# The soft mixture's third layer as three hi/lo products, with its weights split expert by expert

**Profiler page.** How to read it: one execution, slowest core, us unless ns; L and a number is a source line. 1 busy time by engine, 2 the same in 40 slices (tenths; PEclk the granted TensorE clock), 3 DMA queues, 4 the chain that set the end, 5 groups by cost and what they waited for, 6 DMA issues and landing times. The chain is left out here.

```text
span 4861.2 us, 75650 instructions
## 1 busy us (share of the span) xinstructions
PE 4086.2 (84%) x28448; PEld 3588.4 (74%) x28448; DVE 3639.4 (75%) x3292; ACT 2819.7 (58%) x4362; POOL 3051.4 (63%) x1453
## 2 busy tenths in 40 slices
PE   8878988988888988988988888857999986099994
PEld 4367777778777777777787777746888875099994
DVE  5669999999999999999999999932333334167773
ACT  5566576567567567567566567443444443067672
POOL 0069999999999999999999999900000000544445
PEclk9989999999999999999999999977999996599996
DMA  2466676666766666676666666642100013356563
GB/s 113 173 202 225 226 235 223 218 231 222 231 232 221 219 226 222 224 236 223 218 229 229 226 225 219 200 173 88 65 9 5 9 27 88 115 199 222 207 220 111
DMA packets 298967, 873.70 MB, mean 180 GB/s; under 512 B 29866, under 2 KB 116786, under 8 KB 289698
## 3 DMA queue, kind: packets, MB, share of 16 engines
q1 hardware_dynamic: 280994, 764.53, 47.2%
q0 software_dynamic: 17664, 105.02, 5.8%
HBM read 779.25 MB, written 90.18 MB: 179 GB/s over the span
## 5 line engine op out<-in xcount | busy, mean ns | idle before, releaser
L918 POOL TENSOR_TENSOR sc_hc<-sc_hst,sc_crow 128x1024 f32<-128x1024 f32 x640 | 1507.3, 2363 | 198.8 <-DVE sc_hst L966 174.9
L966 DVE TENSOR_TENSOR_SCAN sc_hst<-sc_da,sc_ring 128x1024 f32<-128x1024 f32 x640 | 1441.7, 2274 | 148.4 <-ACT sc_ring L838 108.2
L698 PE MATMUL sc_ring<-sc_table,sc_ut 128*128 128x128 f32 x10240 | 1282.7, 280 | 77.9 <-DVE sc_hst L966 40.7
L728 PE MATMUL sc_yps<-keep_identity,sc_hc 128*128 128x128 f32 x8192 | 1037.3, 275 | 315.2 <-POOL sc_hc L918 315.1
L698 PEld LDWEIGHTS sc_ring<-sc_table,sc_ut 128*128 128x128 f32 x10240 | 1223.6, 196 | 100.2 <-issue 51.8
L728 PEld LDWEIGHTS sc_yps<-keep_identity,sc_hc 128*128 128x128 f32 x8192 | 915.0, 141 | 397.2 <-POOL sc_hc L918 363.9
L911 POOL TENSOR_TENSOR sc_dbx<-sc_dtx,sc_brow 128x1024 f32<-128x1024 f32 x384 | 910.4, 2371 | 261.0 <-DVE sc_dtx L947 261.0
L838 ACT ACTIVATE sc_da<-sc_dt,sc_nega 128x1024 f32<-128x1024 f32 x640 | 728.3, 1143 | 300.2 <-DVE sc_hst L966 294.7
L966 DVE TENSOR_TENSOR_SCAN sc_ring<-sc_ring,sc_dbx 128x1024 f32<-128x1024 f32 x384 | 872.7, 2273 | 4.3 <-ACT sc_ring L838 3.6
L838 ACT ACTIVATE sc_ring<-sc_dt,sc_nega 128x1024 f32<-128x1024 f32 x384 | 427.9, 1114 | 612.7 <-DVE sc_hst L966 332.4
L974 DVE TENSOR_TENSOR sc_hc<-sc_ring,sc_crow 128x1024 f32<-128x1024 f32 x384 | 470.3, 1225 | 17.8 <-DVE sc_ring L966 3.6
(11 more groups left out here) (216 smaller groups left out, 4998.0 us busy)
## 6 DMA issues: line engine op xcount, KB each, us to landing
sc_crow<-scratch_rows SPq DMA_DIRECT2D x1024, 512.0 KB, 4.8
sc_brow<-scratch_rows SPq DMA_DIRECT2D x96, 512.0 KB, 6.0
sc_src<-scratch_xc SPq DMA_DIRECT2D x64, 512.0 KB, 5.8
scratch_sorted<-so_zero SPq DMA_DIRECT2D x40, 256.0 KB, 4.7
mo_xr<-scratch_sorted SPq DMA_DIRECT2D x40, 256.0 KB, 2.8
scratch_y<-mo_yo SPq DMA_DIRECT2D x40, 256.0 KB
scratch_sz<-fr_sz SPq DMA_DIRECT2D x4, 2048.0 KB, 6.5
scratch_xc<-fr_xco SPq DMA_DIRECT2D x4, 2048.0 KB, 7.5
```

The source lines that it names most:

```text
L698: mm = pe.matmul(out[:, t * P:(t + 1) * P], ut[:, g % 2, t, :], table[:, r, t, :], start=True, stop=True)
L728: mm = pe.matmul(yps[:, t, :], hc[:, U % HCS, t * P:(t + 1) * P], ident[:], start=False, stop=(n == NST - 1), is_transpose=True, skip_grou ...
L918: pool.tensor_tensor(hc[:, U % HCS, :], hst[:, grank(U) % HS, :], crow[:, U % CRING, :], ALU.mult).then_inc(s_hg, 1)
L966: dve.tensor_tensor_scan(ordered(out), ordered(decay), ordered(inputs), 0.0, ALU.mult, ALU.add).then_inc(s_h, 1)
```

**Old kernel.**

| what | value |
|---|---|
| time, median of 3 | 4868.9 us (4852.56 to 4873.3) |
| the profiled execution | 4862.98 us, span 4861.2 us |
| soft stage in the span | from about 3363 to about 3990 us |
| PE busy, 3480 to 3600 us | 120.00 of 120 us, 528 matmuls, granted clock 1.00 |
| ACT and DVE busy there | 56.63 us and 43.04 us |
| granted clock, 3380 to 3400 us | 0.53, PE busy 4.26 of 20 us |
| ACT ReLU of 128x512, one write | 0.78 us |
| DVE subtraction of 128x512 to fp32r | 0.69 us |
| DVE scaled add of 128x256 | 0.479 us, four in a step |
| split of a 512 KB piece of weights | 1.06 us on ACT, 1.22 us on DVE |
| starts of the first, third, fifth and seventh split on ACT | 3368.07, 3374.32, 3380.53, 3386.62 us |
| split of a chunk's tokens | 1.045 us on ACT, then 1.22 us on DVE |
| landing of a 256 KB transfer (`mo_xr`) | 2.8 us |
| writing 40 x 256 KB of zeros from SBUF | issued 3386.8 to 3418.5 us |

**Computes.**

```python
def _L0_ffn_ref(x, Wr, br, W1, b1, g1, be1, m1, v1, W2, b2, g2, be2, m2, v2, Wo, bo):
    def _bn(h, g, b, m, v):
        return g * (h - m) * jax.lax.rsqrt(v + BN_EPS) + b
    feat = jnp.mean(x, axis=0)
    w = jax.nn.softmax(feat @ Wr + br, axis=-1)
    h = jnp.einsum('bfd,edh->bfeh', x, W1) + b1
    h = jax.nn.relu(_bn(h, g1, be1, m1, v1))
    h = jnp.einsum('bfeh,ehk->bfek', h, W2) + b2
    h = jax.nn.relu(_bn(h, g2, be2, m2, v2))
    y = jnp.einsum('bfeh,ehd->bfed', h, Wo) + bo
    return jnp.einsum('bfed,fe->bfd', y, w)
```

**Change tried.** The third layer's weights are split like those of the other two, and its product becomes three fp32r products. ScalarE writes the second layer's result twice (full and rounded), and VectorE subtracts one from the other. Both lo parts, `h1lo` and `h2lo`, have one buffer each instead of one for each parity of the expert. The weights come in 24 pieces of 256 KB through two buffers; two experts are split before the loop, and the other six inside the steps of the first chunk, two experts ahead. TensorE waits for each piece where it is first used. The zeros for a scratch tensor are copied from an input in DRAM by one transfer instead of 40 from SBUF.

```diff
+    LAYERS = 3
+    RAWS = 2
+    AHEAD = 2
...
-            for n, (k, part) in enumerate(PIECES):
-                if n >= 2:
-                    sp.wait_ge(s_wlo, n - 1)
-                sp.dma_start(raw[:, n % 2], (w1_d, w2_d)[k][:, part]).then_inc(s_raw[n % 2], 16)
-            sp.dma_start(wo[:], wo_d).then_inc(s_wo, 16)
...
+            for n in range(LAYERS * NE):
+                if n >= RAWS:
+                    sp.wait_ge(s_wlo, n - RAWS + 1)
+                sp.dma_start(raw[:, n % RAWS], (w1_d, w2_d, wo_d)[n % LAYERS][:, n // LAYERS]).then_inc(s_raw[n % RAWS], 16)
+            sp.dma_start(cleared_d, zeros_d).then_inc(s_clear, 16)
+            sp.wait_ge(s_clear, 16)
...
+            def split(i, e, layer):
+
+                if isinstance(i, int) and i == 0:
+                    pe.wait_ge(s_wlo, LAYERS * e + layer + 1)
...
-            def third(s, e):
-                pe.wait_ge(s_h2, 2 * s + 2 + 2)
+            def third(s, i, e):
+                split(i, e, 2)
+                pe.wait_ge(s_h2lo, 2 * s + 2 + 2)
                 for q in range(2):
                     pe.wait_ge(s_acc, 2 * s + q + 1)
                     for t in (2 * q, 2 * q + 1):
-                        for k in range(CB):
-                            mm = pe.matmul(yp[:, t, :], h2[:, e % 2, k, t * P:(t + 1) * P], wo[:, e, k, :],
-                                           start=(k == 0), stop=(k == CB - 1))
+                        terms = [(k, a, b) for k in range(CB) for a, b in PAIRS]
+                        for n, (k, a, b) in enumerate(terms):
+                            part = h2lo if a else h2[:, e % 2]
+                            mm = pe.matmul(yp[:, t, :], part[:, k, t * P:(t + 1) * P], w[2][:, b, e, k, :],
+                                           start=(n == 0), stop=(n == len(terms) - 1))
                     mm.then_inc(s_py, 1)
...
-            pe.wait_ge(s_wlo, len(PIECES))
-            pe.wait_ge(s_wo, 16)
...
+            def weights_hi(e):
+                for k in range(LAYERS):
+                    n = LAYERS * e + k
+                    act.wait_ge(s_raw[n % RAWS], 16 * (n // RAWS) + 16)
+                    act.activation(w[k][:, 0, e], raw[:, n % RAWS], ACT.Copy).then_inc(s_whi, 1)
...
-                    act.activation(h2[:, e % 2, o, :], bp[:, o, :], ACT.Relu, scale=bns[:, 1, col:col + 1],
-                                   bias=bnt[:, 1, col:col + 1]).then_inc(s_h2, 1)
+                    act.wait_ge(s_h2lo, 2 * s + o + 1)
+                    for out in (h2f[:, o, :], h2[:, e % 2, o, :]):
+                        op = act.activation(out, bp[:, o, :], ACT.Relu, scale=bns[:, 1, col:col + 1],
+                                            bias=bnt[:, 1, col:col + 1])
+                    op.then_inc(s_h2, 1)
...
                             relu2(s - 1, (e - 1) % NE)
+                        if isinstance(i, int) and i == 0 and e + AHEAD < NE:
+                            weights_hi(e + AHEAD)
                         if e == NE - 1 and not (isinstance(b, int) and b == B - 1 and half == 1):
                             tn_hi(i + 1)
...
+            def weights_lo(e):
+                for k in range(LAYERS):
+                    n = LAYERS * e + k
+                    dve.wait_ge(s_whi, n + 1)
+                    dve.tensor_tensor(w[k][:, 1, e], raw[:, n % RAWS], w[k][:, 0, e], ALU.subtract).then_inc(s_wlo, 1)
...
             def h1_lo(s, e):
+                dve.wait_ge(s_pb, 2 * s + 4)
...
+            def h2_lo(s, e):
+                dve.wait_ge(s_py, 2 * s + 4)
+                for o in range(CB):
+                    dve.wait_ge(s_h2, 2 * s + o + 1 + 2)
+                    dve.tensor_tensor(h2lo[:, o, :], h2f[:, o, :], h2[:, e % 2, o, :], ALU.subtract).then_inc(s_h2lo, 1)
...
                         h1_lo(s, e)
+                        if isinstance(i, int) and i == 0 and e + AHEAD < NE:
+                            weights_lo(e + AHEAD)
                         if e == NE - 1 and not (isinstance(b, int) and b == B - 1 and half == 1):
                             tn_lo(i + 1)
...
                             add_step(s - 2, i - 1, 1 - half, e - 2 + NE)
+                        if begun or e >= 1:
+                            h2_lo(s - 1, (e - 1) % NE)
```

More of the change, by code:

```diff
@@ L1314, in _, with soft_stage @@
             dve.wait_ge(s_w0t, 1)
-def soft_stage(nc, w1_d, w2_d, wo_d, bn_d, bo_d, tn, x1, w0, w0t, cleared_d, x2_d):
+def soft_stage(nc, w1_d, w2_d, wo_d, bn_d, bo_d, tn, x1, w0, w0t, zeros_d, cleared_d, x2_d):
     CB = C // P
@@ L1329, in soft_stage @@
     F32R = mybir.dt.float32r
-    GROUP = 2
-    PIECES = [(k, slice(e, e + GROUP)) for e in range(0, NE, GROUP) for k in range(2)]
+    LAYERS = 3
+    RAWS = 2
+    AHEAD = 2
     with ExitStack() as ctx:
@@ L1340, in sem @@
             return ctx.enter_context(nc.semaphore("so_" + name))
-        raw = sb("raw", [P, 2, GROUP, CB, C])
-        w12 = [sb(f"w{k + 1}", [P, 2, NE, CB, C], F32R) for k in range(2)]
-        wo = sb("wo", [P, NE, CB, C])
+        raw = sb("raw", [P, RAWS, CB, C])
+        w = [sb(f"w{k + 1}", [P, 2, NE, CB, C], F32R) for k in range(LAYERS)]
         bn = sb("bn", [P, 2, 5, NE * CB])
@@ L1349, in soft_stage @@
         eps = sb("eps", [P, 1])
-        ROWS = 2
-        zero = sb("zero", [P, ROWS * C])
         tns = sb("tns", [P, 2, CB, TK], F32R)
         h1f = sb("h1f", [P, CB, TK])
-        h1 = sb("h1", [P, 2, 2, CB, TK], F32R)
-        h2 = sb("h2", [P, 2, CB, TK])
+        h1 = sb("h1", [P, 2, CB, TK], F32R)
+        h1lo = sb("h1lo", [P, CB, TK], F32R)
+        h2 = sb("h2", [P, 2, CB, TK], F32R)
+        h2lo = sb("h2lo", [P, CB, TK], F32R)
+        h2f = tn[:, :, 0:TK]
         ap = ps("ap", [P, CB, TK])
@@ L1361, in soft_stage @@
         s_pass = sem("passed_on")
-        s_zero, s_clear = sem("zero"), sem("cleared")
-        s_raw = [sem(f"raw{k}") for k in range(2)]
-        s_wo, s_whi, s_wlo, s_thi, s_tlo, s_h1lo = [sem(n) for n in ("wo_in", "w_hi", "w_lo", "tn_hi", "tn_lo", "h1_lo")]
+        s_clear = sem("cleared")
+        s_raw = [sem(f"raw{k}") for k in range(RAWS)]
+        s_whi, s_wlo, s_thi, s_tlo, s_h1lo, s_h2lo = [sem(n) for n in ("w_hi", "w_lo", "tn_hi", "tn_lo", "h1_lo", "h2_lo")]
         s_w, s_eps, s_bn, s_sd = sem("weights_in"), sem("eps"), sem("bn_step"), sem("bn_dev")
@@ L1394, in _, with product @@
             pe.sem_inc(s_py, 4)
-            def product(out, k12, e, o, x):
+            def product(out, k12, e, o, hi, lo):
                 terms = [(k, a, b) for k in range(CB) for a, b in PAIRS]
                 for n, (k, a, b) in enumerate(terms):
-                    mm = pe.matmul(out, w12[k12][:, a, e, k, o * P:(o + 1) * P], x[:, b, k, :],
+                    mm = pe.matmul(out, w[k12][:, a, e, k, o * P:(o + 1) * P], (hi, lo)[b][:, k, :],
                                    start=(n == 0), stop=(n == len(terms) - 1))
                 return mm
+            def split(i, e, layer):
+                if isinstance(i, int) and i == 0:
+                    pe.wait_ge(s_wlo, LAYERS * e + layer + 1)
             def first(s, i, e):
+                split(i, e, 0)
                 if e == 0:
@@ L1408, in first, with second @@
                     pe.wait_ge(s_h1, 2 * s + o + 1)
-                    product(ap[:, o, :], 0, e, o, tns).then_inc(s_pa, 1)
-            def second(s, e):
+                    product(ap[:, o, :], 0, e, o, tns[:, 0], tns[:, 1]).then_inc(s_pa, 1)
+            def second(s, i, e):
+                split(i, e, 1)
                 pe.wait_ge(s_h1lo, 2 * s + 2 + 2)
@@ L1414, in second @@
                     pe.wait_ge(s_h2, 2 * s + o + 1)
-                    product(bp[:, o, :], 1, e, o, h1[:, e % 2]).then_inc(s_pb, 1)
-            def third(s, e):
-                pe.wait_ge(s_h2, 2 * s + 2 + 2)
+                    product(bp[:, o, :], 1, e, o, h1[:, e % 2], h1lo).then_inc(s_pb, 1)
+            def third(s, i, e):
+                split(i, e, 2)
+                pe.wait_ge(s_h2lo, 2 * s + 2 + 2)
                 for q in range(2):
@@ L1442, in image @@
                         if begun or e >= 1:
-                            second(s - 1, (e - 1) % NE)
+                            second(s - 1, i if e >= 1 else i - 1, (e - 1) % NE)
                         if begun or e >= 2:
-                            third(s - 2, (e - 2) % NE)
+                            third(s - 2, i if e >= 2 else i - 1, (e - 2) % NE)
                         if e == 4 and not (isinstance(b, int) and b == B - 1 and half == 1):
@@ L1452, in _ @@
             mm.then_inc(s_pbo, 1)
-            pe.wait_ge(s_acc0, 1)
-            pe.wait_ge(s_wlo, len(PIECES))
-            pe.wait_ge(s_wo, 16)
             image(0)
@@ L1460, in _ @@
             s_end = CHUNKS * NE
-            second(s_end - 1, NE - 1)
-            third(s_end - 2, NE - 2)
-            third(s_end - 1, NE - 1)
+            second(s_end - 1, CHUNKS - 1, NE - 1)
+            third(s_end - 2, CHUNKS - 1, NE - 2)
```

(34 more changed lines are left out.)

**Outcome.** Change in run time: -0.68%.

The kernel after takes 4828.22 us (median of 6 runs, 4817.48 to 4839.34), the one before 4860.73 us (6 runs). The ratio is 0.9932, 95% interval 0.9907 to 0.9956, so the change makes the program some 33 us faster (0.0068 x 4861; 21 to 45 by the interval). The forecast of 4851 us was made from 4868.9, the median of the first three of the six runs before, so it meant 18 us less.

What follows compares the result with a forecast made beforehand. TensorE was taken to set the loop's pace, about 9.07 us a step. 4868.9 - 20 (steps) - 4 (start) + 8 (chunk changes) + 2 (end) = about 4855, put at 4851 us; 8 in 10 between 4828 and 4873.

Steps and rivals of the forecast that it cites:

- a change below 0.5%: Whole kernel: time within 0.5% of the kernel before, chance 0.58; faster by over 0.5% had 0.34, slower 0.08.
- The pace is set by TensorE: In the soft stage's loop: TensorE busy all the time at full granted clock, a step of about 9.07 us.
- the third layer's new form shortens each full step by 0.35 us: Third layer in the loop: 3.27 us becomes 2.9 to 3.06; 58 full-speed steps give back about 20 us.
- Of a head start of 21 us about 4 are left when TensorE is at full pace: Stage's start: first six steps take about 11 us against 9.07, leaving about 4 us gained by step 7.
- Seven waits of TensorE for the next chunk's tokens, 8 us: At each of 7 chunk changes: second ReLU and tokens' split make TensorE wait 1.1 us, 8 us in all.
- 2 us at the end of the stage: Last step of the stage: TensorE waits for the lo part, adding 2 us.
- ScalarE and VectorE stay below TensorE: In the loop's steps: VectorE 4.5 and ScalarE 6.2 us a step, both below TensorE.
- the copy of zeros runs aside: The zeros' copy: runs beside the other work, with hundreds of microseconds to spare.
- The way to slower, half the granted clock through the first steps: First six steps: TensorE's waits halve the clock, steps grow 6 to 8 us each, ending near 4895 us; slower 0.08.
- the old step might hide overhead: Old step's instructions: may hide more overhead than was taken off, so about 4855 us was put at 4851.

**Why the prediction was off in size.**

The forecast was 4851 us, 18 us less than the 4868.9 that it started from, with a change below 0.5% as its likeliest case and a range down to 4828. Measured were 4828.22 us, some 33 us less than the 4860.73 of the kernel before. The mechanisms that it named are the ones that the traces show, but two of its terms were too small.

- **The pace is set by TensorE, and the third layer's new form shortens each full step by 0.35 us: direction right, size missed. This is the step that failed.** A step went from 9.07 to 8.47 us, 0.60 less. Most of the miss is the old product. It was taken at 3.27 us, the time from its start to the next layer's start; with that product done twice a step grew by 3.47 us, so it costs 3.46, sixteen times its own spacing of 0.216 us. The 0.2 us between the two stood under the first layer, whose 12 matmuls took 3.00 us behind the fp32 product, while the same 12 of the second layer took 2.81; the kernel after has 2.80 there. The new product was taken at 2.9 to 3.06 us and 0.35 off a step means 2.92; it takes 2.86, 24 starts at 0.119 us each. The 0.1275 us behind the 3.06 were 4.59 us over 36 matmuls of that form in a later stage, up to the next group's start. In TensorE's timeline of that group, in the kernel before, the spacing inside is 0.118 us:

```profile
4404.72 3.46 PE L2174 MATMUL mo_yp<-mo_w2s,mo_hid 128*128 128x256 f32 x28
...
4408.01 1.17 PE L2174 MATMUL mo_yp<-mo_w2s,mo_hid 128*128 128x256 f32 x7
4409.11 0.39 PE L2162 MATMUL mo_up<-mo_xt,mo_w13s 128*128 128x256 f32 x1
```

28 starts take 3.29 us; the one before them takes 0.20, and the last seven, six of which have weights of 42 rows, 1.10. Over 56 to 58 steps the missing 0.25 us are 14 us, nearly half of the 30.2 us that the stage gained.

The Trainium skill's page "FP8 and Floating Point Precision", section "TensorE Precision Notes", says that true FP32 takes four passes through the array; the trace agrees: a product of 256 columns took two records, 0.43 us, and four passes of 256 columns at 2.4 GHz would be 0.427 us, an estimate from that page's count. The Trainium skill's page "TensorE: Matmul & The Clock Gate", section "Wait — 56ns, not 53.3ns?", gives N / 2.4 GHz plus 2.5 ns from one matmul to the next at full clock, 0.109 us for 256 columns; here the new product's matmuls started every 0.119 us, so the measurement decides, and the time beyond N / 2.4 GHz is larger in this loop.

- **Of a head start of 21 us about 4 are left when TensorE is at full pace: the head start was right, the remainder too small.** The first ReLU came 21.0 us earlier, and 9.4 us were left at the second chunk, 5 more than forecast. A step of the first chunk took 10.4 us instead of 11, as ScalarE's writes of 0.78 us overlap: four of them take 2.66 us from the first's start to the next operation (3380.96 to 3383.62), not 3.1. Its exposed wait for a piece of weights was 2.9 to 3.3 us in each such step. The order of events was as forecast: ScalarE's work and one round trip of a buffer set these steps.
- **Seven waits of TensorE for the next chunk's tokens, 8 us: right.** The trace has seven waits of 7.5 us in all for that buffer, and intervals 8.7 us longer than those of other steps, all seven together. With the rounding ahead of the second ReLU six of the seven went away, and the stage got 10.5 us shorter, 7.0 of it in these intervals.
- **2 us at the end of the stage: 2.7 measured.** The wait for the last lo part is 2.17 us, as forecast; half the granted clock behind it adds 1.4, and the faster products take some back. With the rounding moved that clock stayed full, and the end cost 1.3 us (12.61 instead of 11.32 us from the last third layer but one to the next stage).
- **ScalarE and VectorE stay below TensorE, and the copy of zeros runs aside: right.** ACT and DVE are busy 74.29 and 59.94 us of 120 in the loop, and no wait of TensorE is for that copy.
- **The way to slower, half the granted clock through the first steps: it came only in part.** The stretch from 3380 to 3400 us has 0.83 instead of 0.53, and the steps stayed ScalarE's.
- **Not in the forecast: half the granted clock inside the loop.** One first layer of 12 matmuls took 4.47 us instead of 2.9, 1.6 us lost.

The sum of the prediction's terms was 14 us, raised to 18 because the old step might hide overhead; that guess pointed at the right place, with 4 us where 14 were missing. The time measured lies at the very edge of the range. 8 of the 23 us between it and the 4851 are no fault of the terms: the kernel before came out at 4860.73 us in six runs, not at 4868.9. The cause of the measured outcome is the two parts together: cheaper third-layer products in every step, and a start that no longer waits for all the weights. With the early split alone, third layer as before, the stage was 17.4 us shorter; with the third layer's new product alone, all weights split first, 4.3; with both 30.2. From the second chunk on the new product gives 0.59 to 0.60 us in every step, 33 us in 56 steps, of which the chunk changes, the end and one step at half clock take 12 back; the early split turns what would be an 18 us later start into one 9.4 us earlier.

**What to carry to other kernels.**

Price a run of matmuls by the spacing inside the run times their number, not by the time from its first start to the next group's: where the type changes, 0.2 us of one group were recorded under the next. When a part is slimmed on the engine that sets the pace, look at the rare events of the loop (here the chunk change): a chain of small operations that just fitted there can come to hold the engine, and the cure can be the order of two operations. Two changes can be worth more together than apart (here 17.4 and 4.3 us alone, 30.2 together) when one hides the other's setup.

**What was not expected of the hardware.**

The granted clock fell to its half level (1.2 GHz) inside a loop in which TensorE was busy. The windows of the kernel after (us, then busy time and count of each engine, granted clock, DMA share, GB/s), behind a bias product with 8 rows of weights:

```profile
3489.00:3491.00 2.00, 2.00 (x9) 1.48 (x10) 2.00 (x4) 0.00 (x0) 0.00 (x0) 1.00 0.00 0
3491.00:3492.00 1.00, 1.00 (x3) 0.80 (x3) 0.08 (x1) 0.00 (x0) 0.00 (x0) 0.50 0.00 0
3492.00:3493.00 1.00, 1.00 (x4) 0.71 (x4) 0.00 (x0) 0.00 (x0) 0.00 (x0) 0.50 0.00 0
...
3495.00:3497.00 2.00, 2.00 (x10) 1.59 (x9) 0.00 (x0) 1.58 (x4) 0.00 (x0) 1.00 0.00 0
```

The first layer's 12 matmuls took 4.47 us there instead of 2.9. The same eight small products come in every chunk; in the kernel before and in the one with the tokens' rounding moved no first layer behind them was slow in the loop, in the one with all weights split ahead two were (4.45 us each).

At the end of the stage, after 2.17 us without a matmul, the clock of the kernel after was at half (the first line is from TensorE's timeline):

```profile
3951.95 0.80 PE L1427 MATMUL so_yp<-so_w,so_h 128*128 128x256 f32 x2 [2.17 <-DVE so_h2lo L1574]
...
3952.00:3953.00 1.00, 1.00 (x5) 1.00 (x6) 0.00 (x0) 0.00 (x0) 0.00 (x0) 0.50 0.00 0
3953.00:3954.00 1.00, 1.00 (x6) 1.00 (x6) 0.00 (x0) 0.00 (x0) 0.00 (x0) 0.50 0.00 0
```

The kernel with the tokens' rounding moved has the same idle time of 2.17 us at that place and stayed at full clock:

```profile
3957.00:3958.00 1.00, 1.00 (x11) 1.00 (x10) 0.00 (x0) 0.00 (x0) 0.00 (x0) 1.00 0.00 0
```

So behind the same pause the one execution lost about 1.4 us (14.03 instead of 12.61 us from the last third layer but one to the next stage) and the other nothing. What decides either fall of the clock these runs don't show. The page "TensorE: Matmul & The Clock Gate" of the Trainium skill, section "Wait — 56ns, not 53.3ns?", has exactly N / 1.2 GHz between matmuls at half clock; the third layer's 256 columns started there every 0.213 us, which agrees.
